# Mixed tiles by transfers inside SBUF in place of GpSimd copies, and all high and low parts first in a step

## The edit

In the last stage GpSimd keeps only its memsets. The mixed tiles are written by transfers from SBUF to SBUF, four for the high parts of a window, which ScalarE issues, and four for the low parts, which SyncE issues; TensorE waits on their semaphores, one for even and one for odd windows. ScalarE makes all three high tiles of a step ahead of its first eviction, and VectorE all three low tiles.

```diff
--- before.py
+++ after.py
@@ -1053,7 +1053,8 @@
             sem(f"d_{n}") for n in ("coef_out", "sk_in", "bn_step", "sqrt_in", "sqrt_out", "bn_done"))
         x_res_in, y_res_in = ([sem(f"d_{n}_in{s}") for s in range(2)] for n in ("x_res", "y_res"))
         res_sum, res_relu = (sem(f"d_{n}") for n in ("res_sum", "res_relu"))
-        win_sum, hi_done, lo_done, mix_done = (sem(f"d_{n}") for n in ("win_sum", "hi_done", "lo_done", "mix_done"))
+        win_sum, hi_done, lo_done = (sem(f"d_{n}") for n in ("win_sum", "hi_done", "lo_done"))
+        mix_in = [sem(f"d_mix_in{s}") for s in range(2)]
         first_done, half_done, second_done, h_act, h_dve, comb_done = (
             sem(f"d_{n}") for n in ("first_done", "half_done", "second_done", "h_act", "h_dve", "comb_done"))
         stored = [sem(f"d_stored{o}") for o in range(2)]
@@ -1081,6 +1082,23 @@
         def wait_sums(engine, step, o, half):
 
             engine.wait_ge(second_done, 4 * step + 2 * o + half + 1)
+
+        def mix(engine, ring, u):
+
+            r = place(u)[1]
+            for o in range(2):
+                for half, tile in ((slice(0, P // 2), o + 1), (slice(P // 2, P), o)):
+                    engine.dma_start(two_rows(ring[half], WT + o, r, NB).bitcast(F32),
+                                     two_rows(ring[half], tile, r, NB).bitcast(F32))\
+                        .then_inc(mix_in[u % 2], 16)
+
+        def mix_low(sync, u):
+            sync.wait_ge(lo_done, 3 * u + 3)
+            mix(sync, v_lo, u)
+
+        def mix_high(act, u):
+            act.wait_ge(hi_done, 3 * u + 3)
+            mix(act, v_hi, u)
 
         def as_rows(a):
             return a.rearrange("p (r n) -> p r n", r=2)
@@ -1158,15 +1176,19 @@
                 sync.dma_start(coef_dram[copy * C_IN:(copy + 1) * C_IN, :].rearrange("(t p) a -> p t a", p=P),
                                coef[:, :, :]).then_inc(coef_out, 16)
             load_window(2)
+            mix_low(sync, 0)
             sync.wait_ge(coef_out, 32)
             for n in range(KT):
                 first = coef_dram[P * (n + 1) + P - GC:P * (n + 2), :]
                 sync.dma_start(coef_sk[:, n, :], bass.AP(coef_dram.tensor, first.offset,
                                                          [[2 * (P - GC), OCT], [2, GC], [1, 2]])).then_inc(sk_in, 16)
+            mix_low(sync, 1)
             load_window(3)
             wait_stored(sync)
             for step in range(STEPS):
                 p, n = divmod(step, CHUNKS)
+                if step + 2 < STEPS:
+                    mix_low(sync, step + 2)
                 if step >= 1:
                     store(step - 1, 0)
                     store(step - 1, 1)
@@ -1186,27 +1208,11 @@
                 sync.wait_ge(stored[o], 16 * STEPS)
 
         @block.gpsimd
-        def _(pool):
+        def _(_pool):
             for ring in (v_hi, v_lo):
                 nc.gpsimd.memset(ring[:, 0:v_rows:RING + 1, NB:NB + ROW].bitcast(F32), 0.0).then_inc(zeros_done, 1)
                 nc.gpsimd.memset(ring[:, :, 0:NB].bitcast(F32), 0.0).then_inc(zeros_done, 1)
                 nc.gpsimd.memset(ring[:, :, ROWP - NB:ROWP].bitcast(F32), 0.0).then_inc(zeros_done, 1)
-
-            def mix(ring, u, count):
-
-                r = place(u)[1]
-                for n, (half, tile) in enumerate(((slice(0, P // 2), 1), (slice(P // 2, P), 0))):
-                    if count + n:
-                        pool.wait_ge(mix_done, count + n)
-                    nc.gpsimd.tensor_copy(two_rows_of_tiles(ring[half], WT, 2, r),
-                                          two_rows_of_tiles(ring[half], tile, 2, r)).then_inc(mix_done, 1)
-
-            pool.wait_ge(zeros_done, 6)
-            for u in range(STEPS):
-                pool.wait_ge(hi_done, 3 * u + 3)
-                mix(v_hi, u, 4 * u)
-                pool.wait_ge(lo_done, 3 * u + 3)
-                mix(v_lo, u, 4 * u + 2)
 
         @block.scalar
         def _(act):
@@ -1230,6 +1236,8 @@
             for u in range(2):
                 for t in range(WT):
                     relu_and_hi(u, t)
+                mix_high(act, u)
+
             def evict(step, pos, cols=slice(0, COLS)):
                 n = step * WPP + pos
                 wait_group(act, step, pos)
@@ -1243,12 +1251,11 @@
                 if ahead:
                     if step >= 1:
                         act.wait_ge(first_done, step * WPP)
-                    for t in range(2):
+                    for t in range(WT):
                         relu_and_hi(step + 2, t)
+                    mix_high(act, step + 2)
                 evict(step, 0)
                 evict(step, 2)
-                if ahead:
-                    relu_and_hi(step + 2, 2)
                 evict(step, 4)
                 evict(step, 6)
                 for o in range(2):
@@ -1321,16 +1328,13 @@
                 p, at = divmod(step, CHUNKS)
                 ahead, further = step + 2 < STEPS, step + 3 < STEPS
                 if ahead:
-                    lo(step + 2, 0)
+                    for t in range(WT):
+                        lo(step + 2, t)
                 evict(step, 1)
-                if ahead:
-                    lo(step + 2, 1)
                 evict(step, 3)
                 if further:
                     window_sum(step + 3, 0)
                 evict(step, 5)
-                if ahead:
-                    lo(step + 2, 2)
                 evict(step, 7)
                 for o in range(2):
                     residual_sum(step, o)
@@ -1391,7 +1395,8 @@
             def first_mains(step):
                 for j in ORDER:
                     if j == 2:
-                        pe.wait_ge(mix_done, 4 * min(step + 2, STEPS))
+                        for u in range(step + 1 if step else 0, min(step + 2, STEPS)):
+                            pe.wait_ge(mix_in[u % 2], 128 * (u // 2 + 1))
                     main_products(step, 0, j)
 
             def second_mains(step):
```

## What the kernel has to compute

```python
# x: (64, 1024, 14, 14), float32; _bn normalizes over images and pixels
out = relu(_bn(_conv(x, w1, b1, 1, 0), g1, be1))      # 1024 -> 256
out = relu(_bn(_conv(out, w2, b2, 1, 1), g2, be2))    # 3x3, 256 -> 256
out = _bn(_conv(out, w3, b3, 1, 0), g3, be3)          # 256 -> 1024
x = relu(x + softplus(residual_scale)[0] * out)
# layer 1: 9 shifts of x concatenated, cut into 64 groups of 144 channels
per_g = _perceive(x).reshape(b, 64, 144, h, w)
hdn = relu(einsum('bmchw,mdc->bmdhw', per_g, w1) + b1)   # 144 -> 128 in each group
dx = einsum('bmdhw,mcd->bmchw', hdn, w2) + b2            # 128 -> 16 in each group
return x + dx.reshape(b, 1024, h, w)
```

## The kernel as it stood

| | us |
|---|---|
| median of 3 runs | 2765.66 (2765.01 to 2774.81) |
| profiled execution | 2770.43 |
| its span | 2768.7 |
| busy: TensorE, VectorE, ScalarE, GpSimd | 2703.1, 2022.7, 1472.8, 677.3 |
| GpSimd's copies of mixed tiles (448) | 502.1, 1121 ns each |

### One profiled run, no edit

The page is one execution under the profiler, slowest core; times in us unless marked ns, Lnnn a source line. Parts: engine busy times, 40 slices in busy tenths (PEclk is TensorE's granted clock), DMA queues, the critical chain, the costliest instruction groups (busy, mean ns, idle before and its releaser), DMA issues.

```text
span 2768.7 us, 56700 instructions
## 1 busy us (share of the span) xinstructions
PE 2703.1 (98%) x22528; PEld 2250.3 (81%) x22528; DVE 2022.7 (73%) x2976; ACT 1472.8 (53%) x2446; POOL 677.3 (24%) x589
## 2 busy tenths in 40 slices
PE   8999799997999799999999999999999999999999
PEld 8999699997999677887787778777877887777777
DVE  5555677666556788877778877777877787777775
ACT  4443422215666555656555655565555655555564
POOL 0000554530000322232222223222322232223221
PEclk9999999999999899999999999999999999999999
DMA  6554000003565655555555455555555555555552
GB/s 234 192 192 141 35 1 1 1 1 121 186 225 205 199 191 171 172 179 164 168 183 189 165 170 172 179 164 186 180 175 167 169 179 167 167 166 172 177 161 75
DMA packets 250485, 425.18 MB, mean 154 GB/s; under 512 B 17160, under 2 KB 247560, under 8 KB 250120
## 3 DMA queue, kind: packets, MB, share of 16 engines
q1 hardware_dynamic: 250248, 421.93, 45.9%
HBM read 319.09 MB, written 102.78 MB: 152 GB/s over the span
## 4 chain that ended last, share of the span: by engine, by line
PE 65%; DMA 1%; SPq 0%; DVE 0%; issue 0%; DVEq 0%
PE d_bank L1372 38%; PE d_bank L1444 13%; PE d_bank L1361 12%; PE d_bank L1385 3%; DMA coef_spill<-coef 0%; DMA y<-y_spill 0%; SPq L1164 0%; DVE y L1317 0%; SPq L1134 0%; DVE y L1272 0%; DVE d_y_res L1287 0%; SPq L1146 0%; DVE d_v L1279 0%; SPq L1115 0%; DVE d_res L1300 0%
## 5 line engine op out<-in xcount | busy, mean ns | idle before, releaser
L1372 PE MATMUL d_bank<-d_v,d_w_hi 128*128 128x448 f32 x3360 | 988.5, 370 | 2.5 <-ACT y L1238 1.7
L1238 ACT ACTIVATE y<-d_bank,par 128x448 f32<-128x448 f32 (+1 forms) x1008 | 559.3, 590 | 525.0 <-PE d_bank L1361 272.7
L1317 DVE TENSOR_SCALAR y<-d_bank,par 128x448 f32<-128x448 f32 x896 | 580.8, 680 | 349.4 <-PE d_bank L1372 212.5
L1201 POOL CAST d_v<-d_v 64x896 fp32r<-64x896 f32 x448 | 502.1, 1121 | 1296.7 <-ACT y L1222 1267.0
L1372 PEld LDWEIGHTS d_bank<-d_v,d_w_hi 128*128 128x128 f32 x3360 | 631.5, 188 | 91.6 <-issue 34.9
L1372 PE MATMUL d_bank<-d_v,d_w_lo 128*128 128x448 f32 x1680 | 616.0, 367 | 0.0
L1444 PE MATMUL d_bank<-y,d_w_out 128*32 128x224 f32 x7168 | 364.7, 355 | 2.9 <-DVE y L1317 0.4
L1361 PE MATMUL d_bank<-d_v,d_w_hi 32*128 32x448 f32 x3584 | 333.7, 401 | 16.1 <-DVE d_v L1279 16.1
L1372 PEld LDWEIGHTS d_bank<-d_v,d_w_lo 128*128 128x128 f32 x1680 | 315.9, 188 | 25.0
L1444 PEld LDWEIGHTS d_bank<-y,d_w_out 128*32 128x32 f32 x7168 | 210.6, 109 | 151.5 <-ACT y L1238 69.5
L1272 DVE SCALAR_TENSOR_TENSOR y<-y,coef 128x448 f32<-128x448 f32 x336 | 291.3, 894 | 9.3 <-DMA y<-y_spill 9.2
(11 more groups left out here) (123 smaller groups left out, 3269.1 us busy)
## 6 DMA issues: line engine op xcount, KB each, us to landing
y<-x_dram SPq DMA_DIRECT2D x84, 672.0 KB, 5.0
y<-y_spill SPq DMA_DIRECT2D x84, 672.0 KB, 6.4
y_spill<-c_y SPq DMA_DIRECT2D x28, 1792.0 KB, 6.3
d_x_res<-xr_dram SPq DMA_DIRECT2D x112, 448.0 KB, 6.1
out_dram<-d_res SPq DMA_DIRECT2D x224, 224.0 KB, 2.0
a_x<-x_dram SPq DMA_DIRECT2D x26, 1792.0 KB, 7.0
d_y_res<-y_spill SPq DMA_DIRECT2D x112, 112.0 KB
y<-x_dram SPq DMA_DIRECT2D x28, 448.0 KB, 3.7
```

The lines of the kernel that those rows point to most:

```text
L1201: nc.gpsimd.tensor_copy(two_rows_of_tiles(ring[half], WT, 2, r), two_rows_of_tiles(ring[half], tile, 2, r)).then_inc(mix_done, 1)
L1238: nc.scalar.activation(h[:, n % HB, cols], hid(pos // OCT, k % OCT)[:, cols], ACT.Relu, bias=pv("hid_b")[:, k:k + 1]).then_inc(h_act, 1)
L1317: nc.vector.tensor_scalar(h[:, n % HB, :], hid(pos // OCT, k % OCT), pv("hid_b")[:, k:k + 1], 0.0, ALU.add, ALU.max).then_inc(h_dve, 1)
L1372: ins = nc.tensor.matmul(hid(o, j), w[p % 2][:, o * OCT + j, :], two_rows(side, tile, r + dr, NB + NB * dc), start=o == 1 and n == 0, stop ...
```

## Measured

Slower: a run takes 1.7% more time than it did.

The changed kernel takes 2814.95 us (median of 4 runs, 2811.64 to 2820.84) against 2768.55 us before: ratio 1.0167, 95% interval 1.0139 to 1.0196. The profiled execution took 2812.41 us, its span is 2810.5 us, 41.8 us over the span before.

What follows compares the result with a forecast made beforehand. The prediction took TensorE as the bound of the last stage, busy 399.46 of 400 us. Steady steps were to stay unchanged and the stage's start to lose 6 us: 2765.7 + 6 = 2772 us, range 2764 to 2802.

Steps and rivals of the forecast that it cites:

- The full steps: Steady steps of the last stage: no change, since the new work was expected not to make TensorE wait.
- TensorE is the bound, and taking GpSimd's copies away brings nothing there: Last stage: TensorE busy 399.46 of 400 us, none of its full-step waits on GpSimd, so removing the copies gains nothing.
- ScalarE's three tiles and four issues fit before its first eviction is needed: ScalarE, full step: issues take 1.9 to 3.0 us, first eviction ends 2018.5 to 2019.6, needed near 2020.1; holds by 0.5 us.
- Windows load later, but four steps ahead: SyncE, full step: 3 us more of issues delay the window loads, harmless because they run four steps ahead.
- The added issues: SyncE's four low-part transfer issues, put at 3 us more in a step, with no change to steady steps.
- DMA share 0.7 to 0.8: enough room: DMA in the last stage: share rises from 0.53 to an estimated 0.7 to 0.8, which leaves enough room.
- The start loses 6 us: Start of last stage: TensorE waits for both first windows' mixes, 6 to 8 us late; 6 us added to the sum.
- the later waits: TensorE's waits after the late start of the stage, expected to take up perhaps a quarter of the 6 to 8 us.
- The alternative named as strongest: Window loads queue behind small transfers, TensorE waits 0.3 us in each of 110 steps: 2805 us; slower by over 0.5%: 0.32.
- The time of ScalarE's issues: Other branch of the strongest alternative: an issue on ScalarE costs 1 us or more, also leading to 2805 us.

## Looking back

### Why the prediction was wrong

The prediction was 2772 us (range 2764 to 2802), no change beyond half a per cent; the kernel took 2814.95 us against 2768.55, ratio 1.0167 (1.0139 to 1.0196). The full steps, where the prediction saw no change, took most of it.

**Main cause.** The load of the spilled window (the output of the third convolution for a step to come, which VectorE's window sum reads) was issued late and landed slowly. SyncE issues the four low-part transfers of a step ahead of the stores, the residual loads and the window loads. A step's load of the spilled window was issued 11.1 to 11.4 us after the end of the preceding step in place of 7.1, and under the added traffic it landed, in the second and third passes, at 24.5 to 25.1 us, where VectorE's in-order sum wants it at 20.9 (before: 13.6). VectorE waited for it for 168 us in 51 waits, its evictions came late, and TensorE with them: its weight loads waited 34.5 us for those evictions, in 31 waits. The 111 steps behind the first took 39.1 us more, of the 41.8 by which the profiled span grew. About 7 of the 39 us are TensorE at 1.2 GHz in four stretches behind its longest waits. With the window loads alone moved ahead of those transfers, the same bytes moving, the kernel took 2788.19 us and those steps cost 3.1 us. With the order of the changed kernel kept but each added transfer cut to 256 bytes, and GpSimd's copies kept, it took 2783.31 us and they cost 1.3 us. So neither the traffic nor the late issue alone makes the loss; it takes both.

**"TensorE is the bound, and taking GpSimd's copies away brings nothing there": right.** With only the new order of high and low tiles put into the kernel before, and GpSimd's copies kept, the time was that of before (2767.74 us, ratio 0.9999, 0.9987 to 1.0011), and in the changed kernel's first pass, where no transfer was late enough to matter, a step took 16.21 us, as before.

**"ScalarE's three tiles and four issues fit before its first eviction is needed": right.** The four issues took 3.16 us in the step read from the trace (2.6 in the median; estimate: 1.9 to 3.0), the first eviction started at 2014.40, and TensorE, whose first main product of that step started at 2011.21, needed the bank eight groups of 0.61 us later, at 2016.1. With all eight issues kept, 256 bytes in each and GpSimd's copies kept, the full steps cost 1.3 us in all.

**"Windows load later, but four steps ahead": the step that failed.** The number in the program is the index of the window, not the spare time. A window's buffer is free only when the last low tile of the window two before it is made, and the sum that reads it stands in the next step. A load for step 4 ahead is issued and read within less than one step's time: issued at 7.1 us, read at 20.9 before, both counted from the end of a step. It landed at 13.0 to 13.7, and 7 to 8 us were spare. The added issues, taken as harmless, brought the load 4.0 us later, to 11.1: the four take 2.6 to 3.3 us, and the stores and residual loads, which SyncE had issued while it waited for the window's buffer, now stand behind them. Before, from issue to landing took 5.9 us in the first pass and 6.4 to 6.6 in the next two; after, 8.7 and 13.3 to 13.9. That took the rest. The prediction had a size for the added issues (3 us) and did not hold the delay against the times of landing and of use.

**"DMA share 0.7 to 0.8: enough room": the share was nearly right, the conclusion wrong.** It was 0.80 to 0.84. A mean share under 1 does not say how long one load takes: from issue to landing it was 6.4 us before and 13.4 us after, in the same stretch of the second pass. Nor is all of that the share's: with the transfers cut to 256 bytes in the same order it was 9.6 us there, at a share of 0.58, so by these two runs some 3 us came with the order of issue and some 4 us with the traffic. The Trainium skill, *DMA: Bandwidth & Descriptors*, "Issuing engines are not separate DMA queues", says that transfers issued by different engines run on the same 16 DMA engines and interleave, so that a second issuer saves issue time only. The runs agree: when SyncE issued the window loads while ScalarE issued its transfers, ScalarE's took 6.8 us to land in place of 3.5. The same section also calls the issue time usually small beside the transfer. Here that holds less: SyncE took 3.3 us to issue four of these transfers in the median step, and one landed 3.5 to 4.2 us after its issue.

**"The start loses 6 us": right in its sum, by two terms that were both too small.** From the end of the stage ahead to the end of the first step it took 46.2 us in place of 39.7, 6.5 us more. TensorE was held for the second window's mixed tiles, as foreseen, but for longer. Counted from the end of the stage ahead it went on at 30.5 us (945.93 of the span) in place of 20.9 (940.38): 9.7 us later, where the prediction had 6 to 8. Of these the later waits took up 3.1 us, a third and not a quarter. That the two nearly cancelled is luck. What had not been seen: ScalarE's four issues for the first window, 4.81 us, stand between its two windows, so that TensorE's first product waited 20.42 us in place of 16.11. The hold itself ended by SyncE's chain: it issued the second window's low parts at 940.97, right behind the coefficient loads, 5 us after VectorE had made them.

**The alternative named as strongest**, window loads that queue behind small transfers, is near to what happened. It was put at 2805 us, above the prediction's own range (2764 to 2802), and any clearly slower kernel was given 0.32. It had TensorE wait 0.3 us in each step; the trace shows 31 waits of up to 4.5 us, nearly all in the second and third passes. The time of ScalarE's issues, named beside it, was not part of it.

**Open.** Why the second and third passes suffer and the first does not, with the same order and nearly the same share: the spilled window took 8.7 us from issue to landing in the first pass and 13.4 and 13.9 in the next two. In the fourth pass the window is loaded in two parts and landed in time. This was not tried. A small part was there before the change: the same load took 5.9 us in the first pass, and 6.4 and 6.6 in the next two. It matters only because the spare time had shrunk to about 1 us, since the kernel that issues windows first went through all passes with 3.1 us more. Of the difference of 17.7 us that this kernel keeps, 7.7 us are the start in its profile; another 6.1 us lie in the stages ahead, whose code is unchanged and which ended between 915.4 and 927.3 us in the six profiles, so that single terms of a few microseconds are no better known than that.

### What to carry to other kernels

For every load, write down three times within a step: issued, landed, wanted. The difference of the last two, not an index such as "four steps ahead" nor a mean DMA share, says what may be put in front of it on the issuing engine. Where new small transfers must be issued by the same engine, issue the load that is waited for in order first: here that one move took 36 of 39 us away. And an engine that works in order passes a late transfer on to everything behind it; the trace names that engine, not the transfer, as what TensorE waits for.

### What the runs showed of the hardware

- In full steps an issue of these transfers inside SBUF costs its engine 0.65 to 0.85 us whatever it carries: four took, in the median, 3.3 us on SyncE and 2.6 us on ScalarE with 112 KB each, and 3.0 us on either with 256 bytes each. A window load of 672 KB took 0.46 to 0.49 us to issue.
- TensorE ran at 1.2 GHz for 3.4 us behind a wait of 4.09 us; three waits of 1.8 to 2.3 us were followed by such a stretch too, one of 1.94 us was not.
- VectorE's instructions with two SBUF inputs got shorter with GpSimd's copies gone. From 1000 to 2600 us, before, after, and with GpSimd's copies kept in the new order:

```profile
L1272 DVE SCALAR_TENSOR_TENSOR y<-y,coef 128x448 f32<-128x448 f32 x296 | 258.9, 900 | 0.0
L1287 DVE SCALAR_TENSOR_TENSOR d_y_res<-d_y_res,d_coef_sk,d_x_res 128x448 f32<-128x448 f32 x197 | 200.0, 1053 | 0.0
```

```profile
L1279 DVE SCALAR_TENSOR_TENSOR y<-y,coef 128x448 f32<-128x448 f32 x289 | 188.5, 680 | 170.8 <-DMA y<-y_spill 170.4
...
L1294 DVE SCALAR_TENSOR_TENSOR d_y_res<-d_y_res,d_coef_sk,d_x_res 128x448 f32<-128x448 f32 x192 | 122.1, 677 | 0.0
```

```profile
L1270 DVE SCALAR_TENSOR_TENSOR y<-y,coef 128x448 f32<-128x448 f32 x297 | 250.5, 870 | 0.0
...
L1285 DVE SCALAR_TENSOR_TENSOR d_y_res<-d_y_res,d_coef_sk,d_x_res 128x448 f32<-128x448 f32 x198 | 125.8, 676 | 0.0
```

  The window sum took 900 ns beside GpSimd's copies and 680 without. The residual sum, 1053 ns, fell to 676 by the order alone, which moves GpSimd's copies out of its way. The Trainium skill, *SBUF — State Buffer*, "SBUF: two separate sides", says that VectorE and GpSimd share a pair of ports as an exclusive lock, which an instruction with two SBUF inputs contends for with a GpSimd one that reads SBUF; the trace agrees. VectorE had spare time in a step, so this gained nothing.
